# Wide attention: maximum in two halves, scores ahead of the third group of transposes, last key tile over all 128 rows

## What was changed

Four things change. In `attention_wide` the maximum is taken in two halves, each after two of the four score matmuls. The scores of the next batch are issued ahead of the third group of transposes. The copy of that third group moves from VectorE (two instructions) to ScalarE (one), and the weighted sums wait for each group's copy separately. The last key tile is used over all 128 rows, both here and in `slot_attention`; for that the padding rows stay zero also in the extra column, so `first_block` no longer sets that column to one and `context_block` writes it in two instructions.

```diff
--- before.py
+++ after.py
@@ -1133,7 +1133,10 @@
             def _(dve):
                 def inverse(b):
                     dve.wait_ge(s_r, b + 1)
-                    nc.vector.tensor_tensor(m.ctx_tm[:, b, :, D], ss[:, b, :], m.ctx_r[:, b, :], ALU.mult)
+                    nc.vector.tensor_tensor(m.ctx_tm[:, b, 0:KT_FULL, D], ss[:, b, 0:KT_FULL],
+                                            m.ctx_r[:, b, 0:KT_FULL], ALU.mult)
+                    nc.vector.tensor_tensor(m.ctx_tm[0:TAIL, b, KT_FULL, D:D + 1], ss[0:TAIL, b, KT_FULL:NKT],
+                                            m.ctx_r[0:TAIL, b, KT_FULL:NKT], ALU.mult)
 
                 for b in range(B):
                     if stats:
@@ -1547,9 +1550,9 @@
                     pe.wait_ge(s_en, n + 1)
                     if n >= 1:
                         pe.wait_ge(s_uts, n)
-                    for k, rows in enumerate(TILES):
-                        last = nc.tensor.matmul(pU[0:T, 0:D + 1], E[0:rows, n % 3, k, :],
-                                                m.ctx_tm[0:rows, n % B, k, :], start=(k == 0),
+                    for k in range(NKT):
+                        last = nc.tensor.matmul(pU[0:T, 0:D + 1], E[:, n % 3, k, :],
+                                                m.ctx_tm[:, n % B, k, :], start=(k == 0),
                                                 stop=(k == NKT - 1))
                     last.then_inc(s_u, 1)
 
@@ -2100,6 +2103,7 @@
         Mqk = s.sb("Mqk", [128, 128])
         WvT = s.sb("WvT", [128, 128])
         QS = s.sb("QS", [128, TOK])
+        half_max = s.sb("half_max", [T, 2, 2])
         nmx = s.sb("nmx", [T, 2])
         E = s.sb("E", [T, 2, SC])
         sm = s.sb("sm", [T, 4])
@@ -2129,26 +2133,23 @@
                 nc.vector.tensor_copy(WvT[:, :], pY[:, 128:256]).then_inc(s_ws, 1)
 
                 def maximum(b):
-                    dve.wait_ge(s_s, b + 1)
+                    for h in range(2):
+                        dve.wait_ge(s_s, 2 * b + h + 1)
+                        chain.then(nc.vector.tensor_reduce(half_max[:, b % 2, h:h + 1],
+                                                           pS[0:T, 2 * h:2 * h + 2, 0:C], AX.XY, ALU.max,
+                                                           negate=True))
                     if b >= 2:
                         dve.wait_ge(s_e, b - 1)
-                    chain.then(nc.vector.tensor_reduce(nmx[:, b % 2:b % 2 + 1], pS[0:T, :, 0:C], AX.XY,
-                                                       ALU.max, negate=True))
-                    nc.vector.tensor_scalar(nmx[:, b % 2:b % 2 + 1], nmx[:, b % 2:b % 2 + 1], SCALE, None,
-                                            ALU.mult).then_inc(s_m, 1)
-
-                def expsT(b, g):
-                    i = 3 * b + g
+                    nc.vector.tensor_scalar(nmx[:, b % 2:b % 2 + 1], half_max[:, b % 2, 0:1],
+                                            half_max[:, b % 2, 1:2], SCALE, ALU.min, ALU.mult).then_inc(s_m, 1)
+
+                def expsT(b):
+                    i = 3 * b
                     dve.wait_ge(s_t, i + 1)
-                    src = pE[:, i % 2, :]
-                    if g == 0:
-                        if b >= 1:
-                            dve.wait_ge(s_u, b)
-                        nc.vector.tensor_copy(ET[:, 0:4, :], src[:, 0:4 * T].rearrange("p (k t) -> p k t", t=T))\
-                          .then_inc(s_tc, 1)
-                    else:
-                        nc.vector.tensor_copy(ET[:, 8:11, :], src[:, 0:3 * T].rearrange("p (k t) -> p k t", t=T))
-                        nc.vector.tensor_copy(ET[0:TAIL, 11, :], src[0:TAIL, 3 * T:4 * T]).then_inc(s_tc, 1)
+                    if b >= 1:
+                        dve.wait_ge(s_u, b)
+                    nc.vector.tensor_copy(ET[:, 0:4, :], pE[:, i % 2, 0:4 * T]
+                                          .rearrange("p (k t) -> p k t", t=T)).then_inc(s_tc, 1)
 
                 def add(b):
                     dve.wait_ge(s_y, b + 1)
@@ -2161,8 +2162,7 @@
 
                 maximum(0)
                 for b in range(B):
-                    expsT(b, 0)
-                    expsT(b, 2)
+                    expsT(b)
                     if b + 1 < B:
                         maximum(b + 1)
                     if b >= 1:
@@ -2196,15 +2196,20 @@
                     act.wait_ge(s_ut, b + 1)
                     nc.scalar.copy(UT[:, :], pY[:, 0:T]).then_inc(s_uts, 1)
 
+                def expsT(b, g):
+                    i = 3 * b + g
+                    act.wait_ge(s_t, i + 1)
+                    if b >= 1:
+                        act.wait_ge(s_u, b)
+                    nc.scalar.copy(ET[:, 4 * g:4 * g + 4, :], pE[:, i % 2, 0:4 * T]
+                                   .rearrange("p (k t) -> p k t", t=T)).then_inc(s_tc2, 1)
+
                 exps(0)
                 for b in range(B):
-                    act.wait_ge(s_t, 3 * b + 2)
-                    if b >= 1:
-                        act.wait_ge(s_u, b)
-                    nc.scalar.copy(ET[:, 4:8, :], pE[:, (3 * b + 1) % 2, 0:4 * T]
-                                   .rearrange("p (k t) -> p k t", t=T)).then_inc(s_tc2, 1)
+                    expsT(b, 1)
                     if b >= 1:
                         sumsT(b - 1)
+                    expsT(b, 2)
                     if b + 1 < B:
                         exps(b + 1)
                 sumsT(B - 1)
@@ -2229,17 +2234,18 @@
                     for c in range(4):
                         last = nc.tensor.matmul(pS[0:T, c, 0:C], QS[:, b * T:(b + 1) * T],
                                                 m.CT[:, b, c * C:(c + 1) * C], start=True, stop=True)
-                    last.then_inc(s_s, 1)
+                        if c % 2 == 1:
+                            last.then_inc(s_s, 1)
 
                 def turn_exps(b, g):
                     i = 3 * b + g
                     if i >= 2:
 
                         bb, gg = (i - 2) // 3, (i - 2) % 3
-                        if gg == 1:
-                            pe.wait_ge(s_tc2, bb + 1)
+                        if gg == 0:
+                            pe.wait_ge(s_tc, bb + 1)
                         else:
-                            pe.wait_ge(s_tc, 2 * bb + (1 if gg == 0 else 2))
+                            pe.wait_ge(s_tc2, 2 * bb + gg)
                     for k in range(4 * g, 4 * g + 4):
                         last = nc.tensor.transpose(pE[0:TILES[k], i % 2, (k % 4) * T:(k % 4 + 1) * T],
                                                    E[:, b % 2, k * 128:k * 128 + TILES[k]],
@@ -2264,16 +2270,16 @@
                     turn_exps(b, 1)
                     if b >= 1:
                         turn_sums(b - 1)
-                    turn_exps(b, 2)
                     if b + 1 < B:
                         scores(b + 1)
+                    turn_exps(b, 2)
                     if b >= 1:
                         project(b - 1)
-                    pe.wait_ge(s_tc, 2 * b + 2)
-                    pe.wait_ge(s_tc2, b + 1)
+                    pe.wait_ge(s_tc, b + 1)
                     for k in range(NKT):
-                        last = nc.tensor.matmul(pO[0:T, 0:D], ET[0:TILES[k], k, :],
-                                                m.ctx_tm[0:TILES[k], b, k, 0:D],
+                        if k % 4 == 0 and k > 0:
+                            pe.wait_ge(s_tc2, 2 * b + k // 4)
+                        last = nc.tensor.matmul(pO[0:T, 0:D], ET[:, k, :], m.ctx_tm[:, b, k, 0:D],
                                                 start=(k == 0), stop=(k == NKT - 1))
                     last.then_inc(s_u, 1)
                 turn_sums(B - 1)
@@ -3631,8 +3637,6 @@
 
                 nc.vector.memset(m.ones[:, :], 1.0).then_inc(s_one, 1)
                 nc.vector.memset(m.ctx_tm[:, :, KT_FULL, :], 0.0).then_inc(m.padded, 1)
-                dve.wait_ge(m.padded, 1)
-                nc.vector.memset(m.ctx_tm[:, :, :, D], 1.0).then_inc(m.padded, 1)
                 dve.wait_ge(s_set, 2)
                 nc.vector.memset(m.ones16[:, :], 1.0)
                 nc.vector.tensor_copy(m.ident16[:, :], m.ident[:, :])
@@ -3668,7 +3672,7 @@
 
 def other_loads(sp, m):
 
-    sp.wait_ge(m.padded, 2)
+    sp.wait_ge(m.padded, 1)
     for b in range(B):
         load_context(sp, m, b)
     for stage, dst, src in m.loads:
```

## The computation

```python
# batch: context, 8 x 1444 x 128; latent: layer-normed tokens, 8 x 100 x 128
keys = jnp.einsum('bpe,fe->bpf', batch, Wk)
queries = jnp.einsum('ble,fe->blf', latent, Wq)
values = jnp.einsum('bpe,fe->bpf', batch, Wv)
scale = 1.0 / jnp.sqrt(jnp.asarray(batch.shape[-1], dtype=batch.dtype))
weights = jnp.einsum('ble,bpe->blp', queries, keys) * scale
weights = jax.nn.softmax(weights, axis=-1)
attention = jnp.einsum('blp,bpe->ble', weights, values)
```

## Where the time went without the edit

| What | Value |
|---|---|
| Median of three runs (lowest to highest) | 1192.26 us (1190.94 to 1193.38) |
| Time of the profiled execution | 1189.43 us |
| Span of the profiled execution | 1187.7 us |
| TensorE matmul / VectorE / ScalarE / GpSimd busy | 78% / 64% / 48% / 21% |
| Wide attention, first score matmul to the barrier | 686.6 to about 758 us |
| One step in its middle (transposes start at 709.56, then at 717.32) | 7.76 us |
| TensorE busy and granted clock, 716 to 750 us | 30.25 of 34 us, 1.00 |
| TensorE busy and granted clock, 750 to 758 us | 5.93 of 8 us, 0.77 |

### Profiler output for the unedited kernel

One profiled execution on the slowest core, in us unless ns is written; L12 is line 12 of the kernel. 1 busy time (PEld: TensorE's weight loads), 2 busy tenths in 40 slices (PEclk: granted clock), 3 DMA queues, 4 the chain that ended last, 5 costly groups with the idle time before them and its releaser, 6 DMA issues. The chain is left out here.

```text
span 1187.7 us, 18491 instructions
## 1 busy us (share of the span) xinstructions
PE 928.6 (78%) x6163; PEld 572.1 (48%) x6163; DVE 758.0 (64%) x2182; ACT 567.0 (48%) x1652; POOL 253.0 (21%) x349
## 2 busy tenths in 40 slices
PE   4985699999878365178775788786596999999986
PEld 2345589889746222134553356556382233333323
DVE  6557677777558289355477735541646989988933
ACT  3227377777541311033353422363253577777773
POOL 4006145555400022122202000034310111111100
PEclk9697799999979677567966789789696799999997
DMA  9500000000000620100001000444022011111000
GB/s 231 143 1 1 1 2 1 1 2 2 1 1 1 83 28 0 28 1 1 1 1 50 0 1 1 126 126 113 1 57 58 6 25 25 26 26 20 1 2 14
DMA packets 76176, 35.83 MB, mean 30 GB/s; under 512 B 35226, under 2 KB 74561, under 8 KB 76082
## 3 DMA queue, kind: packets, MB, share of 16 engines
q1 hardware_dynamic: 73714, 33.61, 12.8%
q0 software_dynamic: 896, 0.63, 0.2%
q10 hardware_dynamic: 1472, 0.41, 0.2%
HBM read 24.42 MB, written 11.05 MB: 30 GB/s over the span
## 5 line engine op out<-in xcount | busy, mean ns | idle before, releaser
L519 ACT ACTIVATE L3x_E<-L3x_pS 128x400 f32<-128x400 f32 (+1 forms) x384 | 167.8, 507 | 48.5 <-PE L3x_pS L613 47.6
L435 DVE TENSOR_REDUCE L3x_NMP<-L3x_pM 128x1 f32<-128x361 f32 x384 | 178.1, 525 | 18.6 <-PE L3x_pM L591 17.6
L591 PE MATMUL L3x_pM<-ctx_tm 64*128 64x361 bf16 x384 | 104.4, 341 | 14.0 <-DVE L3x_NMP L435 9.0
L613 PE MATMUL L3x_pS<-ctx_tm 64*128 64x400 bf16 (+1 forms) x384 | 107.6, 350 | 3.4 <-ACT L3x_E L519 2.1
L1462 ACT ACTIVATE L0x_E<-L0x_E,ctx_r 128x100 f32<-128x100 f32 x288 | 105.0, 368 | 9.1 <-DVE L0x_E L1369 9.1
L628 PE MATMUL L3x_pO<-L3x_E,CT 128*32 128x400 f32 (+1 forms) x768 | 85.1, 515 | 0.0
L591 PEld LDWEIGHTS L3x_pM<-ctx_tm 64*128 64x128 bf16 x384 | 30.4, 96 | 110.1 <-DVE L3x_NMP L435 90.8
L1551 PE MATMUL L0x_pU<-ctx_tm,L0x_E 128*100 128x129 f32 (+1 forms) x576 | 74.6, 282 | 3.0 <-POOL L0x_E L1282 3.0
L1551 PEld LDWEIGHTS L0x_pU<-ctx_tm,L0x_E 128*100 128x100 f32 (+1 forms) x576 | 67.8, 171 | 8.0 <-POOL L0x_E L1282 3.8
L1541 PE MATMUL L0x_pS<-L0x_QS,CT 128*128 128x100 f32 x576 | 70.2, 280 | 0.0
L1282 POOL TENSOR_TENSOR L0x_E<-L0x_E,L0x_RZ 128x1200 f32<-128x1200 f32 x24 | 52.6, 2194 | 77.2 <-DVE L0x_RZ L1389 77.2
(11 more groups left out here) (633 smaller groups left out, 2130.8 us busy)
## 6 DMA issues: line engine op xcount, KB each, us to landing
ctx_tm<-in_ctx SPq DMA_DIRECT2D x8, 704.0 KB
ctx_tm<-key_terms SPq DMA_DIRECT2D x16, 270.8 KB, 4.3
key_terms<-ctx_tm SPq DMA_DIRECT2D x42, 90.2 KB
ctx_tm<-in_L_ffn_wi SPq DMA_DIRECT2D x4, 512.0 KB, 7.1
ctx_tm<-in_L_ffn_wo SPq DMA_DIRECT2D x4, 512.0 KB, 7.5
ctx_tm<-query_terms SPq DMA_DIRECT2D x16, 75.0 KB, 3.4
slots_in<-L2a_zeros SPq DMA_DIRECT2D x8, 129.0 KB
L2f_XS<-slots_in SPq DMA_DIRECT2D x4, 258.0 KB, 3.1
```

What stands on the lines that cost most here:

```text
L435: nc.vector.tensor_reduce(NMP[:, p, i // NC4, a, i % NC4:i % NC4 + 1], v, AX.X, ALU.max, negate=True).then_inc(s_mr, 1)
L519: nc.scalar.activation(E[0:r, n % EB, :], pS[0:r, n % 3, 0:NG * T], ACT.Exp, scale=SCALE8).then_inc(s_e, 1)
L591: nc.tensor.matmul(pM[:, n % 3, 0:CW], key_rows(QS, a)[:, b, p, 128 * x:128 * x + 128], key_rows(KS, a)[:, b % KB, c, p, :], start=True, s ...
L613: nc.tensor.matmul(pS[0:NW[k], n % 3, 0:NG * T], key_rows(KS, a)[:, b % KB, k % 4, p, 128 * (k // 4):128 * (k // 4) + NW[k]], key_rows(QS, ...
```

## Forecast, written ahead of the run

TensorE, at about 7.0 us (perhaps 6.8) per wide attention step, becomes the bound. Steps 5.3 to 6.7 us, first maximum 0.8, last step 0.4 to 2, less 0.8 in context: 7.2 gained, 1185.0 us, range 1182.0 to 1188.5.

## On the chip

The edit saved 1.6% of the run time.

The changed kernel takes 1171.48 us (median of six runs, 1169.99 to 1174.39); the kernel before took 1191.6 us on the same footing (six runs). The ratio is 0.9839, with a 95% interval of 0.9819 to 0.9858: about 20 us faster, where 7 were forecast.

A forecast was written before the change was run, and what follows sets the result against it.

The forecast's parts named there:

- The order of the wide attention: Wide attention's steady steps: earlier scores and halved maximum shorten the chain; 0.75 to 0.95 us per step, seven steps 5.3 to 6.7.
- The 128-row tail itself should be neutral.: Last key tile over 128 rows instead of 36, in wide and slot attention: claimed to change nothing in time.
- The first maximum of the wide attention: Start of the wide attention: the first maximum, taken in halves, gains 0.8 us.
- The last step of the wide attention: Wide attention's end: weighted sums start on the first tiles, gaining 0.4 us, up to 2 if the clock holds.
- The context stage: Context stage: eight more small VectorE operations of at most 0.18 us on a busy engine lose about 0.8 us.
- The strongest way to slower: Wide attention: pauseless TensorE lowers the clock, sums take 4.70 us, 12.2 lost against 7.2 gained, 1197 us; slower: 0.04.

The follow-up runs named there:

- the new order alone: Kernel before plus only the wide attention's halved maximum, earlier scores and ScalarE copy; last key tiles over 36 rows, context stage as before: 1182.2 us, ratio 0.9936.

## Afterwards

### Why the prediction was right in its direction and wrong in its size

Forecast were 1185.0 us, 7.2 us gained; measured were 1171.5 us, 20 us gained. The mechanism forecast for the steady steps of the wide attention came true, and a term set to nothing, the wider last key tile, turned out as large: about 9 us, 7.4 in slot attention and 1.8 in the wide attention, beside the 7.7 us by which the new order alone shortened its stage. The two are the main causes of the 20 us.

- **The order of the wide attention** (forecast: scores earlier and the maximum in halves shorten the chain until TensorE itself sets the step, 0.75 to 0.95 us per step). Right in kind and a little more than forecast. With the order alone the step went from 7.76 to 6.73 us, 1.03 us, with no idle time left on TensorE; the stage fell from 76.1 to 68.4 us and the kernel took 1182.2 us against 1190.4 us, a ratio of 0.9936 (0.991 to 0.9962), close to the 7.2 us forecast for the whole change. ScalarE's added copy ended before the exponential could start, as worked out.
- **"The 128-row tail itself should be neutral."** (The last key tile holds 36 keys and was used over all 128 rows, padded with zeros.) This step failed, and it is the main cause of the excess. Only the width of this tile changes the work in slot attention, where TensorE, without idle time, set a steady step of 7.68 us. With the tile over 128 rows a step takes 7.32 us. Putting back 36 rows there alone brought 7.68 us back and took the kernel from 1171.5 to 1178.5 us; 64 rows cost the same (1179.7 us), 96 rows nothing (1172.0 us). In the wide attention the same tile is worth 0.28 us per step. What was overlooked: a matmul over 36 rows takes no less time than one over 128. In the traces it takes more: at the first matmul of a tile of 36 or 64 rows, and at the first behind it, the weight load starts together with its matmul, where at 96 and 128 rows it starts about 0.11 us ahead, and the whole 0.36 us lies between the starts around these two places. What holds the load back is not shown. The profile of before had the sign in it: the 36-row matmuls of slot attention took 317 ns on average against 279 ns for the others in a stage whose steady steps left TensorE no idle time.
- **The first maximum of the wide attention** (forecast: halving it gives 0.8 us). Missed: from the first scores to the first transposes the changed kernel took 7.82 us instead of 6.21, as the first scores ran almost wholly at half the granted clock (4.91 us instead of 2.68). With the last key tile of slot attention over 96 rows, where they ran at the full clock, the stretch took 5.59 us, so the halves are worth 0.6 us and the clock cost 2.2. What sets the clock that the stage meets was not examined.
- **The last step of the wide attention** (forecast: 0.4 us, up to 2 if the clock holds). The clock held: the weighted sums took 2.79 us instead of 4.70 at a granted clock of 1.00 over the end of the stage, where it had been 0.77 on average. The forecast gave no reason why it should hold, and no run shows one; that part is luck.
- **The context stage** (forecast: eight more small VectorE operations on a busy engine, 0.8 us lost). The sign was right, the size wrong: the stage became 4.5 us longer. The added operations take 0.14 us each, but three of the eight power operations that GpSimd does for the same column took 3.68 instead of 2.3 us, and with the one-instruction write put back the stage returned to 25.4 us. Why GpSimd slows down was not found.
- **The strongest way to slower** (forecast: with TensorE running without pauses its granted clock falls and the weighted sums go to 4.70 us). It did not come: the granted clock was 1.00 from 695 us, in the first of the eight steps, to the end of the last one, and the sums took 2.79 us.

The sum of the stages is 9.6 us from the wide attention, 8.8 from slot attention and the small mixture behind it (7.4 by the tile, 1.4 unexplained), 2.8 from a later mixture that the change does not touch, where the kernel before waited once for 2.65 us and then ran 3.4 us at half the granted clock, less 4.5 in the context stage and 0.8 elsewhere: 15.9 us, the difference of the two profiled spans.

### What to carry to other kernels

Where TensorE sets the step, look at its short tiles: a last tile of up to 64 rows among full ones cost 0.28 to 0.36 us per use here, and padding it with zeros to 96 or 128 rows removed that. The padding can cost elsewhere: keeping the zeros in place split one VectorE write here, and its stage became 4.3 us longer. Give a term the size zero only after reading the rows of that very shape with forms kept apart, in every stage that the edit touches and not just in the one its title names. And when a stage is a chain across engines, add up the engine that will be left as the bound: here that sum (6.8 to 7.0 us) named the step of the new order alone, 6.73 us, to within 0.3 us.

### What was not expected of the hardware

A matmul's partial row count costs at its edges, by steps and not in proportion: 36 and 64 rows gave steps of 7.68 us in slot attention, 96 and 128 rows 7.31 and 7.32 us. A VectorE instruction of 36 elements and 0.14 us went along with GpSimd power operations of 3.68 instead of 2.3 us, in three of eight batches and in the same three pairs in every profile that had it; no run here tells why.
